# Attention of the first layer: every second step issued in reverse order, scores over four PSUM banks

## What was changed

Only for the first attention (`not a.shared_kv`), TensorE, ScalarE and VectorE run their parts of an odd step in reverse order: TensorE the values, the transposes, the scores; ScalarE the copy, then the exponentials; VectorE the copy, the inversion, then the maxima. What each part works on (the lags of 3 and 4 pairs) stays. The scores go round four banks, 0, 1, 2 and 7, in place of three, and the product with Wo moves from bank 7 to bank 6, with a wait of the odd groups of values for its copy out.

```diff
--- before.py
+++ after.py
@@ -877,7 +877,7 @@
...
 TURNED = 2 * (LAG_AV - LAG_T + 1)
-S_BANKS, T_BANK, O_BANK, Y_BANK = 3, 3, 5, 7
+T_BANK, O_BANK, Y_BANK = 3, 5, 7
 Y_STEPS = tuple(ROW_PAIRS - 1 + LAG_AV + n for n in (2, 3, 4))
@@ -936,6 +936,14 @@
...
     steps = PAIRS + LAG_AV + 4
+    score_banks = (0, 1, 2) if a.shared_kv else (0, 1, 2, Y_BANK)
+    ahead_by = len(score_banks)
+    y_bank = Y_BANK if a.shared_kv else O_BANK + 1
+    def backwards(step):
+        return not a.shared_kv and step % 2 == 1
@@ -1046,17 +1054,21 @@
...
-                for step in range(steps):
+                def scores_of(step):
...
                             queries, keys = a.scores(w, m, side)
-                            if n >= S_BANKS:
-                                pe.wait_ge(maxed if a.bias is not None else exped, n - S_BANKS + 1)
-                            nc.tensor.matmul(c.ps[n % S_BANKS][:, 0:a.keys(m) * P], queries, keys, start=True,
+                            if n >= ahead_by:
+                                pe.wait_ge(maxed if a.bias is not None else exped, n - ahead_by + 1)
+                            nc.tensor.matmul(c.ps[score_banks[n % ahead_by]][:, 0:a.keys(m) * P], queries, keys, start=True,
                                              stop=True).then_inc(scored, 1)
+                def turn_of(step):
@@ -1069,6 +1081,9 @@
...
+                def weighted(step):
@@ -1077,6 +1092,8 @@
...
                             pe.wait_ge(o_ready, group - 1)
+                        if m % GROUP == 0 and y_bank != Y_BANK and group % 2 == 1 and group >= 3:
+                            pe.wait_ge(y_copied, (group - 1) // 2)
                         for k in range(a.keys(m)):
@@ -1084,6 +1101,16 @@
...
+                for step in range(steps):
+                    if backwards(step):
+                        weighted(step)
+                        turn_of(step)
+                        scores_of(step)
+                    else:
+                        scores_of(step)
+                        turn_of(step)
+                        weighted(step)
                     if a.causal and step < 2 * ROW_PAIRS + 2 and step not in Y_STEPS:
@@ -1092,7 +1119,7 @@
...
                     if m >= 0 and m % ROW_PAIRS == ROW_PAIRS - 1:
-                        qb, y = m // ROW_PAIRS, c.ps[Y_BANK]
+                        qb, y = m // ROW_PAIRS, c.ps[y_bank]
                         if qb >= 1:
@@ -1124,7 +1151,8 @@
...
                     last.then_inc(act_copied, 1)
-                for step in range(steps + 1):
+                def weights_of(step):
@@ -1133,7 +1161,7 @@
...
                                 act.wait_ge(turned, n - PROBS + 1)
-                            src = w.biased[:, n % 3, 0:width] if a.bias is not None else c.ps[n % S_BANKS][:, 0:width]
+                            src = w.biased[:, n % 3, 0:width] if a.bias is not None else c.ps[score_banks[n % ahead_by]][:, 0:width]
                             nc.scalar.activation(probs[:, n % PROBS, 0:width], src, ACT.Exp, bias=top[:, n:n + 1],
@@ -1141,6 +1169,9 @@
...
+                def copy_of(step):
@@ -1149,6 +1180,14 @@
...
+                for step in range(steps + 1):
+                    if backwards(step):
+                        copy_of(step)
+                        weights_of(step)
+                    else:
+                        weights_of(step)
+                        copy_of(step)
                     m = step - LAG_AV - 2
@@ -1161,7 +1200,7 @@
...
                         act.wait_ge(y_made, qb + 1)
-                        nc.scalar.activation(a.dst[:, b * QB + qb, :], c.ps[Y_BANK][:, 0:D],
+                        nc.scalar.activation(a.dst[:, b * QB + qb, :], c.ps[y_bank][:, 0:D],
                                              ACT.Copy).then_inc(y_copied, 1)
@@ -1181,7 +1220,8 @@
...
                     dve.wait_ge(null_gap, 1)
-                for step in range(steps + 1):
+                def maxima_of(step):
@@ -1193,16 +1233,19 @@
...
                                 nc.vector.tensor_tensor_reduce(
-                                    out=w.biased[:, n % 3, 0:width], in0=c.ps[n % S_BANKS][:, 0:width],
+                                    out=w.biased[:, n % 3, 0:width], in0=c.ps[score_banks[n % ahead_by]][:, 0:width],
                                     in1=a.bias[:, n % H, S - width:S], scale=1.0, scalar=w.null_s[:, n:n + 1],
...
                             else:
-                                nc.vector.tensor_reduce(top[:, n:n + 1], c.ps[n % S_BANKS][:, 0:width], AX, ALU.max,
+                                nc.vector.tensor_reduce(top[:, n:n + 1], c.ps[score_banks[n % ahead_by]][:, 0:width], AX, ALU.max,
                                                         negate=True).then_inc(maxed, 1)
...
+                def inverse_of(step):
@@ -1227,6 +1273,16 @@
...
+                for step in range(steps + 1):
+                    if backwards(step):
+                        copy_of(step)
+                        inverse_of(step)
+                        maxima_of(step)
+                    else:
+                        maxima_of(step)
+                        inverse_of(step)
+                        copy_of(step)
                     m = step - LAG_AV - 1
```

## The computation

```python
def _L0_attn_ref(latents, ln_gamma, ln_beta, Wq, Wk, Wv, Wo):
    ...
    q = (x @ Wq).reshape(b, s, HEADS, DIM_HEAD).transpose(0, 2, 1, 3)
    k = (x @ Wk).reshape(b, s, HEADS, DIM_HEAD).transpose(0, 2, 1, 3)
    v = (x @ Wv).reshape(b, s, HEADS, DIM_HEAD).transpose(0, 2, 1, 3)
    scale = 1.0 / np.sqrt(np.sqrt(DIM_HEAD))
    scores = jnp.einsum('bhqd,bhkd->bhqk', q * scale, k * scale)
    weights = jax.nn.softmax(scores.astype(jnp.float32), axis=-1).astype(scores.dtype)
    out = jnp.einsum('bhqk,bhkd->bhqd', weights, v)
    out = out.transpose(0, 2, 1, 3).reshape(b, s, HEADS * DIM_HEAD)
    return out @ Wo
```

## Where the time went without the edit

| what | value |
|---|---|
| median of 3 runs | 808.89 us (802.85 to 826.33) |
| the profiled execution | 806.47 us, span of its slowest core 804.6 us |
| TensorE busy over the span | 700.2 us (87%) |
| VectorE, ScalarE, GpSimd busy | 522.0, 373.8, 122.1 us |
| 120 to 140 us: TensorE, VectorE, ScalarE, GpSimd busy | 20.00, 14.12, 12.96, 8.76 us |
| granted TensorE clock, 120 to 200 us | 1.00 |
| first and last row maximum of this attention start at | 98.5 and 197.4 us |

### Its profile

One profiled execution on the slowest core, in us unless ns is written; L12 is line 12 of the kernel. 1 busy time (PEld: TensorE's weight loads), 2 busy tenths in 40 slices (PEclk: granted clock), 3 DMA queues, 4 the chain that ended last, 5 costly groups with the idle time before them and its releaser, 6 DMA issues. The chain is left out here.

```text
span 804.6 us, 13970 instructions; the slowest of 8 cores (797.6 to 804.6 us)
## 1 busy us (share of the span) xinstructions
PE 700.2 (87%) x4459; PEld 421.0 (52%) x4459; DVE 522.0 (65%) x2111; ACT 373.8 (46%) x969; POOL 122.1 (15%) x247
## 2 busy tenths in 40 slices
PE   5997999999589999968989989886479999967995
PEld 2453356666345456735646656544245566644664
DVE  6883666665525677658668999998545676415543
ACT  3776466555335565533444535333233565634221
POOL 2000044334042343324000000001130000000000
PEclk8999999999877699967569999999779799967998
DMA  6600019620200700004231332410300170000000
GB/s 149 157 0 0 1 36 207 152 83 1 62 8 1 211 2 1 2 0 124 59 66 53 63 94 62 95 52 6 74 15 1 33 204 2 2 1 1 0 1 14
DMA packets 45433, 42.14 MB, mean 52 GB/s; under 512 B 15360, under 2 KB 36256, under 8 KB 45232
## 3 DMA queue, kind: packets, MB, share of 16 engines
q1 hardware_dynamic: 43920, 40.84, 20.9%
q10 hardware_dynamic: 1440, 0.40, 0.2%
HBM read 39.45 MB, written 7.01 MB: 58 GB/s over the span
## 5 line engine op out<-in xcount | busy, mean ns | idle before, releaser
L1016 POOL TENSOR_SCALAR a_probs<-a_probs,a_rinv 128x512 f32<-128x512 f32 (+3 forms) x128 | 76.6, 611 | 145.0 <-DVE a_rinv L1213 145.0
L1786 DVE TENSOR_TENSOR_SCAN d_results<-l_terms,l_bounds 128x81 f32<-128x81 f32 (+9 forms) x256 | 81.9, 320 | 1.9 <-ACT l_terms L2331 0.5
L1798 DVE TENSOR_TENSOR l_terms<-d_gram,d_results 128x6 f32<-128x6 f32 (+9 forms) x525 | 74.9, 196 | 0.0
L1058 PE MATMUL ps<-a_KT,a_QT 64*128 64x512 f32 (+3 forms) x256 | 67.8, 592 | 1.9 <-ACT a_probs L1137 1.0
L1069 PEld LDWEIGHTS ps<-ident,a_probs 128*128 128x128 f32 x416 | 45.4, 144 | 42.7 <-POOL a_probs L1016 35.9
L1200 DVE TENSOR_REDUCE a_top<-ps 128x1 f32<-128x512 f32 x64 | 41.4, 686 | 36.9 <-PE ps L1058 36.9
L1069 PE MATMUL ps<-ident,a_probs 128*128 128x128 f32 x416 | 61.5, 287 | 3.7 <-ACT a_PT L1150 2.5
L1137 ACT ACTIVATE a_probs<-ps,a_top 128x512 f32<-128x512 f32 x64 | 43.4, 683 | 41.1 <-DVE a_top L1200 41.1
L1082 PE MATMUL ps<-a_PT,a_V 128*64 128x128 f32 x832 | 61.3, 286 | 0.0
L3022 ACT ACTIVATE a_PT<-ps 128x512 f32<-128x512 f32 (+1 forms) x96 | 45.4, 527 | 31.8 <-PE ps L2862 20.2
L1137 ACT ACTIVATE a_probs<-a_biased,a_top 128x128 f32<-128x128 f32 (+3 forms) x64 | 35.4, 554 | 37.1 <-DVE a_top L1195 37.0
(11 more groups left out here) (466 smaller groups left out, 1427.8 us busy)
## 6 DMA issues: line engine op xcount, KB each, us to landing
d_gram<-grams SPq DMA_DIRECT2D x28, 336.0 KB, 4.1
copies<-table SPq DMA_DIRECT2D x1, 5120.0 KB, 29.7
bias<-copies SPq DMA_DIRECT2D x4, 1024.0 KB, 15.0
l_w<-in_L_ffn_W_dram SPq DMA_DIRECT2D x16, 256.0 KB, 4.9
bias<-in_all_latents_dram SPq DMA_DIRECT2D x8, 256.0 KB, 8.4
l_keys<-key_rows SPq DMA_DIRECT2D x8, 256.0 KB, 5.0
l_wg<-in_L_ffn_wg_dram SPq DMA_DIRECT2D x8, 192.0 KB, 5.3
l_wu<-in_L_ffn_wu_dram SPq DMA_DIRECT2D x8, 192.0 KB, 5.3
```

The source lines that it names most:

```text
L1016: nc.gpsimd.tensor_scalar(probs[:, n % PROBS, 0:width], probs[:, n % PROBS, 0:width], rinv[:, n:n + 1], 1.0, ALU.mult, ALU.mult).then_inc( ...
L1058: nc.tensor.matmul(c.ps[n % S_BANKS][:, 0:a.keys(m) * P], queries, keys, start=True, stop=True).then_inc(scored, 1)
L1786: return nc.vector.tensor_tensor_scan(line(results, p % (2 * PAIR)), line(terms, term_at(p)), line(bounds, bound_at(p)), 0.0, ALU.subtract ...
L1798: return nc.vector.tensor_tensor(to, coefs, both(p).unsqueeze(2).unsqueeze(3).broadcast_to([P, 2, n, 3]), ALU.mult)
```

## On the chip

New time over old: 1.0095, so slower.

The changed kernel takes 818.08 us (median of 5 runs) where the one before, in the same comparison, takes 813.58 us. The ratio is 1.0095, with a 95% interval of 1.0054 to 1.0136: about 8 us slower, within 2%. Some executions are disturbed (the cores of a die, or of both, show a lower granted clock), so the ratios leave them out, and of the kernel with the banks alone, whose traced execution was such a one, only the attention stage of core 1 is read, where the clock was 1.00. The profiled execution took 817.0 us, the span of its slowest core is 815.2 us.

What follows compares the result with a forecast made beforehand. TensorE was taken to bound the kernel where the change acts; 11.6 us lost, about 1.5 won and about 0.5 for bank 6 gave net +10.5 us on about 805 to 806: 816 us, 8 in 10 between 806 and 823.

Steps and rivals of the forecast that it cites:

- TensorE bounds this stage, and each kind of product holds 1.02 to 1.06 us of a 3.11 us step: First attention's loop: TensorE sets the pace; scores, transposes and values each hold it 1.02 to 1.06 us per 3.11 us step.
- Reversal shortens the way from transposes to values: Even step's transposes: only one block of values, about 1 us, before the odd step wants their copies; before, a step more.
- The copy on ScalarE stands behind the exponentials of two steps: ScalarE, even step: copy follows four exponentials (2.68 us), ends 5.17 us after the odd step's scores start; TensorE waits some 1.4.
- Two steps take 7.27 us, and 11 pairs lose 1.05 each: Pairs of steps with scores but no product with Wo between their values: 7.27 us against 6.22, 11.6 us lost in all.
- Two switches less save 0.36 us in two steps: TensorE: joined scores and joined values save two of six switches, about 0.18 us each; could give 5.8 us over 16 pairs.
- The product with Wo fills the wait in three pairs: In three of fourteen pairs with scores, the 2.05 us product with Wo falls between the blocks of values and fills TensorE's wait.
- The five pairs without the wait win 1.5 us, and the wait of the values for bank 6 costs 0.5: Pairs other than the 11 losing ones win about 1.5 us together; the values' wait for bank 6 costs about 0.5 us.
- The fourth bank does not matter: Fourth bank for the scores: claimed not to matter to the time, with no gain or loss counted for it.

## Review

### Why the prediction was right, and which terms were off

The prediction forecast a loss of about 1% from one cause, and the kernel lost 0.95% (interval 0.54 to 1.36%), from that cause. **The main cause**: with every second step reversed, TensorE waits, in 11 pairs of steps, up to 1.18 us for ScalarE's copy of the transposed probabilities, which stands behind four exponentials in place of two. Two steps take 7.26 us in place of 6.22. With the copies put first on ScalarE and VectorE, and TensorE's order left reversed, two steps take 5.94 us and the kernel 0.9973 of the time before (0.9943 to 1.0003).

- *TensorE bounds this stage, and each kind of product holds 1.02 to 1.06 us of a 3.11 us step.* Right. It had no wait of note in the steady loop, so a new wait of TensorE comes out in the time in full.
- *Reversal shortens the way from transposes to values.* Right, and this is the step from which the sign follows. Before, the transposes of a pair were used one step later, with values, scores and transposes of other pairs in between, some 3 us. Now every second pair has one block of values in between, 1.02 us, in which VectorE's copy alone lasts 0.67.
- *The copy on ScalarE stands behind the exponentials of two steps.* Right: from the start of the scores the first exponential was put at 1.89 and the copy's end at 5.17 us; the trace has 1.88 and 5.16. Only the wait itself was put too high, at some 1.4 us, and measured 1.18: of the two switches saved in two steps both were counted ahead of it, and only the one between the scores lies there. The time of the two steps does not hang on this, as the next scores start 2.1 us behind ScalarE's copy, both as forecast and as measured. The Trainium skill ("TensorE: Matmul & The Clock Gate", Part 1) says that ScalarE and VectorE take their instructions strictly in order; the trace agrees, as the copy starts only at 4.55 us, when the fourth exponential is about done, though the transposes that it reads end near 3.0.
- *Two steps take 7.27 us, and 11 pairs lose 1.05 each.* Measured 7.26, 1.04 and 11 waits. The copy named, ScalarE's, was right too: moving it alone shortens the stage by 8.63 us, from 121.02 to 112.39, and VectorE, whose copy ends 4.3 us after the scores, then decides; moving both gives 108.52. Moving VectorE's copy alone makes it far worse (ratio 1.0492): the maxima behind it come later, the exponentials wait for them, and ScalarE's copy starts 5.77 us after the scores and not 4.55.
- *Two switches less save 0.36 us in two steps.* Too large: with the waits away the saving is 6.22 - 5.94 = 0.28 us, 0.14 for a switch on average and not 0.18. The joined scores save 0.20 and the joined values 0.09; the estimate took the 0.17 us of idle time before the weight loads of the values for the price of every switch. The Trainium skill ("TensorEngine Tiling (Array Packing)", Tiling Modes, Key Properties) says that changing the tiling mode drains the engine; scores (64 rows), transposes (whole array) and values (64 columns) differ in it, and the 0.28 us is in keeping with it, though no run here separates the drain from other costs of a switch.
- *The product with Wo fills the wait in three pairs.* Right: such a pair takes 8.00 us against 8.20 before.
- *The five pairs without the wait win 1.5 us, and the wait of the values for bank 6 costs 0.5.* Mis-sized. The pairs with the product with Wo win 0.20 us each, about 0.6. The wait for bank 6 lasts 0.64 us in each of two pairs of the loop, but these lose only 0.17 us each, as the wait for ScalarE behind it shrinks. When the pipeline empties it lasts 1.49 us, and the stretch between the third and the fourth product with Wo is 1.07 us longer, where a gain was expected. With the banks changed and no step reversed that wait is absent and this stretch as long as before (13.94 us), so the banks alone do not make it; how much of the 1.07 us is this wait, and how much the reversed order, was not separated.
- *The fourth bank does not matter.* Wrong, though small. It shortens the filling of the pipeline, in which the scores wait for a bank: with the banks changed and no step reversed the stage is 1.38 us shorter and the kernel takes 0.9972 of the time before (0.9947 to 0.9997). In the steady loop it gives nothing.

The terms together: 10.5 us were predicted, the stage got 10.95 us longer (110.07 to 121.02), and the whole kernel about 8 us, with 4 to 11 in its interval. The stage falls into four stretches, each ending where a product with Wo starts. The first has five waits (5 x 1.04 = 5.2 us) less 1.37 from the fourth bank, 3.8 against 3.66 measured; each of the two in the middle has three waits, 1.04 + 1.04 + 1.21, less 0.20 in the pair with the product with Wo, 3.09 against 3.11; the last adds 1.07. The waits were sized right. That the sum came within 0.5 us is in part luck: the gain that was expected outside them mostly did not come, and the gain of the fourth bank, put at nothing, stood in for it.

The reversal with the copies in a place that suits it is not worth more than the banks alone (0.9973 and 0.9972). Against the banks alone it wins 0.4 us in each of the first three stretches, with the wait for bank 6 already paid, and loses 1.08 when the pipeline empties.

### What to carry to other kernels

When the order of work on the bounding engine is changed, write down for each product how much time lies between it and its use, and what the engines in between have queued ahead of it. Joining alike work saves a switch (0.09 to 0.20 us here), but it also bunches the work of the followers: four exponentials of 0.67 us each ahead of one copy cost 1.04 us in two steps. Reverse or reorder the followers for the new order, not with the same rule as the leader.

### What the runs showed that was not expected

- Some waits had a price beyond their length. The 1.18 us waits of the changed kernel left the granted clock at 1.00. With VectorE's copy alone moved ahead the waits were 2.38 us, and a stretch of lower clock followed each: in the one read closely it was 0.55, values and transposes took 3.63 us and not 2.05, and two steps 10.05 us where 8.65 were expected. In the same run two waits of 1.68 us, each behind one of 0.63, ended differently: after one the clock was 1.00, after the other 0.56. So the length of a wait alone does not tell. The Trainium skill ("TensorE: Matmul & The Clock Gate", Part 1) has the clock at one of two levels, 1.2 when idle and 2.4 GHz when busy; the rows agree, with eight transposes in 1.97 us where the granted clock was 0.50 and in 1.09 us where it was 1.00.
- A fourth bank for the scores paid only in the first microseconds of the stage: the first transposes came 5.74 us after the first scores and not 7.12.
